# A DLRM tower over 128-sample tiles: two buffers for the turned embeddings, and a new order of the work inside a tile

## The chip, the cores and the metric

One core of one Trainium2 chip runs the whole program. The metric is the device time of one execution in microseconds (us); 0.5% is about what a measurement of this kernel can tell from no change. TensorE (PE) does the matrix products and also turns (transposes) blocks, VectorE (DVE) and ScalarE (ACT) move and compute elementwise, GpSimd (POOL) issues the gathers, SyncE (SP) issues the plain transfers.

## The reference, cut to what matters

```python
# ids: [2048, 32]; 32 tables of 1000, 1250 or 12500 rows x 256, float32
e = jnp.stack([tbl_0[ids[:, 0]], ..., tbl_31[ids[:, 31]]], axis=1)   # [2048, 32, 256]
dots = jnp.einsum('bnd,bmd->bnm', e, e)
z = dots[:, iu, ju]                                  # the 496 pairs i < j
h = jnp.concatenate([z, dense_ctx], axis=1)          # 496 + 16 = 512 features
h = jnp.maximum(h @ W_top1 + b_top1, 0.0)            # 512 -> 512
h = jnp.maximum(h @ W_top2 + b_top2, 0.0)            # 512 -> 256
y = h @ W_top3                                       # 256 -> 1
```

## The kernel before

2048 samples are 16 tiles of 128. The loop over tiles is unrolled; one tile passes through four stages.

**Rows of the tables.** 27 of the 32 fields (29 in tile 0) are fetched by indirect gathers that POOL issues, one gather for one field of one tile (128 rows of 1 KB, line 339). They come in 8 units of 3 or 4 fields, into 8 buffers `rows`. A gather for a buffer may be issued when PE has turned what lay in it, which is the same unit of the tile before. The other 5 fields (3 in tile 0, the "hot" ones, from tables of 1000 rows) are not gathered. Their tables lie in SBUF as three bf16 parts each (`parts`), and PE looks rows up by multiplying with a one-hot matrix (line 378, 48 products for each field). The one-hot matrices are made by DVE (line 510) in two bursts of 8 instructions for each tile, one for 3 fields (384 columns) and one for 2 (256 columns).

**Turning.** PE turns a gathered unit (line 362) into one of two PSUM buffers (`ring_ps`); lookups write into the same ring, 3 fields in one use and 2 in the next. DVE moves half of each ring use and ACT the other half into `turned` in SBUF (line 501). There is one buffer `turned`, so nothing of tile t can be moved into it before the pairwise products of tile t-1 are done.

**Products and tower.** The pairwise products (line 397, `dots`) come in 8 pieces d0 to d7. DVE transposes their result (529), DVE and ACT pick the 496 pairs into `picked` (273), PE turns these (409), and three layers follow (418, 429, 436), with ACT and DVE between them (604, 609, 614, 543).

**Start.** The five hot tables come in 10 halves of 500 KB, issued by SP (291) into three buffers `loaded`. ACT and DVE split each half into its three parts (592, 516, 594, 518). One split stands behind each unit moved in tile 0, two behind the last one. DVE first waits for all row numbers (552), then makes the one-hot matrices, then does the first split.

The order on PE is written out by hand in `schedule`: c is a unit turned, l a lookup, d a piece of products, f the turning of the picked pairs, 1, 2, 3 the layers. For tiles 2 to 15 it reads

```python
order = "d0 l0 d1 d2 l1 d3 d4 2 l2 d5 d6 l3 3 d7 l4 c0 c1 f c2 c3 c4 c5 c6 c7 1"
```

Here d is the products of the tile before; f and 1 are of the tile before too, 2 and 3 of the one before that. DVE and ACT run through the uses of the ring in the same order (`ring_uses`), with their other work placed between.

## Time and profile before

| | |
|---|---|
| median of 3 runs | 652.69 us (652.69, 652.69, 654.97) |
| the profiled execution, device time | 654.57 us |
| its span, first to last instruction | 652.3 us |
| PE busy | 538.7 us, 83% of the span |
| POOL busy / DVE busy / ACT busy | 443.1 / 224.3 / 153.6 us |
| gathers | 434 |
| mean granted TensorE clock | 0.987 of full speed |

How to read it: the profiled execution took 2.27 us more than its span, and 1.88 us more than the median run. "Busy" counts instructions that execute; the 0.3 us between two gathers in which POOL waits for nothing that the profile shows ("issue") is not in POOL's 443.1 us. The program has a start of some 75 us (tables, tile 0), a middle of tiles that are all alike, and an end of some 40 us (products and tower of the last two tiles).

### The profile page before, as it was taken

To read this page: it belongs to the slowest core of one execution; us is meant where nothing else is said; L and a number is where in the kernel's file an instruction comes from. 1 tells how busy PE (TensorE), PEld (TensorE's weight loads), DVE (VectorE), ACT (ScalarE), POOL (GpSimd) and SP (SyncE) were. 2 spreads that over 40 slices of the span, in tenths; PEclk is the share of its full clock that TensorE was granted. 3 is DMA by queue.
4 is the path that set the end of the run, shared out by engine and by line. 5 is a ranking of instruction groups with operands and counts; after the bars stand their busy time and mean duration, and the time that the engine had idled before them with its cause. 6 is when DMAs were issued, how large, how long until landed. Compare 5 with 4: busy or idle time off the path is not lost.

```text
span 652.3 us, 29068 instructions
## 1 busy us (share of the span) xinstructions
PE 538.7 (83%) x13701; PEld 504.7 (77%) x13701; DVE 224.3 (34%) x512; ACT 153.6 (24%) x308; POOL 443.1 (68%) x441
## 2 busy tenths in 40 slices
PE   1147479989899898989898998889999898989976
PEld 0036378879788888979798888778889898878975
DVE  0465615070613407070513306070422407070311
ACT  1064304031221304031221304031220404031221
POOL 6777605777777777777777777757777777777400
PEclk9999699999999999999999999999999999999997
DMA  5565712333333333333333333333333333323200
GB/s 153 174 164 195 241 45 71 109 114 109 111 108 112 101 109 107 109 110 108 111 108 113 107 109 104 109 100 108 106 110 111 106 110 111 109 84 108 76 4 2
DMA packets 27299, 71.01 MB, mean 109 GB/s; under 512 B 9638, under 2 KB 9786, under 8 KB 27052
## 3 DMA queue, kind: packets, MB, share of 16 engines
q0 software_dynamic: 20832, 56.91, 30.9%
q1 hardware_dynamic: 6348, 12.24, 5.2%
q8 instruction: 108, 1.77, 1.2%
q14 instruction: 11, 0.09, 0.0%
HBM read 69.11 MB, written 0.01 MB: 106 GB/s over the span
## 4 chain that ended last, share of the span: by engine, by line
PE 65%; DVE 19%; DMA 8%; issue 7%; ACT 1%; SPq 0%; DVEq 0%
PE ring_ps L378 27%; PE dots_ps L397 14%; DVE one_hot L510 11%; PE ring_ps L362 8%; PE feat_ps L418 8%; PE hid_ps L429 5%; DVE turned L501 3%; DMA ids_all<-in_ids 3%; DMA loaded<-in_table 3%; DVE squares L529 3%; DMA ends<-in_W_top 2%; PE hid_ps L436 1%; DVE picked L273 1%; DVE parts L518 1%; DVE loaded L516 1%
## 5 line engine op out<-in xcount | busy, mean ns | idle before, releaser
L339 POOL DMA_INDIRECT rows<-in_table,rows_all x434 | 442.3, 1019 | 169.3 <-issue 126.1
L378 PE MATMUL ring_ps<-one_hot,parts 125*128 125x128 bf16 x3744 | 227.5, 222 | 9.4 <-issue 5.2
L378 PEld LDWEIGHTS ring_ps<-one_hot,parts 125*128 125x128 bf16 x3744 | 215.1, 99 | 13.5 <-issue 10.6
L362 PE MATMUL ring_ps<-ident,rows 128*128 128x128 f32 x868 | 111.9, 282 | 75.1 <-DVE turned L501 58.7
L362 PEld LDWEIGHTS ring_ps<-ident,rows 128*128 128x128 f32 x868 | 98.2, 145 | 84.8 <-issue 81.7
L501 ACT COPY turned<-ring_ps 128x384 f32<-128x384 f32 (+2 forms) x159 | 91.8, 602 | 177.3 <-PE dots_ps L397 134.4
L397 PE MATMUL dots_ps<-turned 128*32 128x32 f32 x8192 | 111.7, 200 | 18.2 <-issue 16.0
L543 DVE COPY y_row<-hid_ps 1x128 f32<-1x128 f32 x16 | 6.3, 392 | 345.8 <-PE hid_ps L436 345.8
L397 PEld LDWEIGHTS dots_ps<-turned 128*32 128x32 f32 x8192 | 93.5, 110 | 34.4 <-issue 23.7
L501 DVE COPY turned<-ring_ps 128x384 f32<-128x384 f32 (+2 forms) x159 | 94.9, 620 | 15.0 <-PE ring_ps L362 8.9
L510 DVE TENSOR_SCALAR one_hot<-hot_ids,row_no 125x384 bf16<-125x384 int32 (+1 forms) x248 | 79.2, 387 | 13.9 <-PE ring_ps L378 13.9
L418 PE MATMUL feat_ps<-feats,w_sb 128*128 128x128 f32 x480 | 56.1, 275 | 0.0
L418 PEld LDWEIGHTS feat_ps<-feats,w_sb 128*128 128x128 f32 x480 | 54.8, 192 | 0.0
L614 ACT ACTIVATE hid<-hid_ps,ends_sb 128x128 f32<-128x128 f32 x30 | 9.4, 363 | 163.7 <-PE hid_ps L429 163.7
L429 PE MATMUL hid_ps<-hid,w_sb 128*128 128x128 f32 x240 | 30.8, 282 | 0.0
L429 PEld LDWEIGHTS hid_ps<-hid,w_sb 128*128 128x128 f32 x240 | 27.9, 192 | 0.6
L609 ACT ACTIVATE hid<-feat_ps,b_sb 128x128 f32<-128x128 f32 x60 | 17.1, 368 | 46.4 <-PE feat_ps L418 46.4
L529 DVE STREAM_TRANSPOSE squares<-dots_ps 128x512 f32<-128x512 f32 x32 | 20.7, 680 | 3.0 <-PE dots_ps L397 3.0
L594 ACT CAST parts<-loaded 125x1024 bf16<-125x1024 f32 x10 | 10.4, 1045 | 36.2 <-DVE loaded L516 36.2
L273 ACT COPY picked<-squares 128x240 f32<-128x240 f32 x16 | 6.5, 405 | 52.1 <-DVE squares L529 52.1
L518 DVE TENSOR_TENSOR parts<-loaded,parts 125x1024 bf16<-125x1024 f32 x10 | 12.6, 1264 | 11.1 <-ACT parts L594 11.1
L516 DVE TENSOR_TENSOR loaded<-loaded,parts 125x1024 f32<-125x1024 f32 x10 | 12.2, 1216 | 4.8 <-ACT parts L592 4.8
(36 smaller groups left out, 80.8 us busy)
## 6 DMA issues: line engine op xcount, KB each, us to landing
rows<-in_table,rows_all POOLq DMA_INDIRECT x434
loaded<-in_table SPq DMA_DIRECT2D x10, 500.0 KB
hot_ids<-in_ids SPq DMA_DIRECT2D x16, 312.5 KB
w_sb<-in_W_top SPq DMA_DIRECT2D x1, 1024.0 KB, 15.8
w_sb<-in_W_top SPq DMA_DIRECT2D x1, 512.0 KB, 9.0
out<-y_row SPq DMA_DIRECT2D x16, 0.5 KB
ids_all<-in_ids SPq DMA_DIRECT2D x1, 240.0 KB, 21.4
dense_sb<-in_dense_ctx SPq DMA_DIRECT2D x1, 128.0 KB, 11.7
```

The lines of the kernel that those rows point to most:

```text
L339: pool.indirect_dma_start(rows[n % UNITS][:, a, :], None, table, bass.IndirectOffsetOnAxis(ap=rows_all[:, t, f:f + 1], axis=0),).then_inc( ...
L362: last = pe.transpose(ring_ps[use % RING][:, c, a, :], rows[k][:, a, c * P:(c + 1) * P], ident[:])
L378: last = pe.matmul(ring_ps[use % RING][:, c, h - slots[0], :], parts[:, x, h, v, c * P:(c + 1) * P], one_hot[:, v, h, :], start=(v == 0 an ...
L397: last = pe.matmul(dots_ps[q * SQ:(q + 1) * SQ, g, :], x, x, start=(c == 0), stop=(c == DC - 1))
L418: last = pe.matmul(hid1_ps[:, m, :], w1_sb[:, c, m * P:(m + 1) * P], feats[:, c, :], start=(c == 0), stop=(c == FC - 1))
L429: last = pe.matmul(hid2_ps[:, m, :], w2_sb[:, c, m * P:(m + 1) * P], hid1[:, c, :], start=(c == 0), stop=(c == C1 - 1))
L501: copy(turned[:, c, :, slots[0]:slots[-1] + 1], ring_ps[use % RING][:, c, 0:len(slots), :].rearrange("p f s -> p s f")).then_inc(ring_move ...
L510: last = dve.tensor_scalar(one_hot[:, v, h[0]:h[-1] + 1, :], hot_ids[t % 2][:, h[0]:h[-1] + 1, :], row_no[:, v:v + 1], None, ALU.is_equal)
L516: dve.tensor_tensor(loaded[j % LOADED][:], loaded[j % LOADED][:], part(0, j), ALU.subtract).then_inc(parts_made_dve, 1)
L518: dve.tensor_tensor(part(2, j), loaded[j % LOADED][:], part(1, j), ALU.subtract).then_inc(parts_made_dve, 1)
L529: dve.transpose(squares[:, rows_j.start * N:rows_j.stop * N].rearrange("p (j i) -> p j i", i=N), dots_ps[:, :, rows_j].rearrange("p s j -> ...
L609: act.activation(hid1[:, m, :], hid1_ps[:, m, :], ACT.Relu, bias=b1_sb[:, m:m + 1]).then_inc(hid1_moved, 1)
```

## The change

1. There are two buffers `turned`, and tile t uses `turned[t % 2]`. A tile's units may be moved while the products of the tile before still read the other buffer.
2. The order inside a tile is new. Turning, lookups, products and the layers alternate, each layer is cut by its 128-wide output blocks ("1.0" to "1.3", "2.0", "2.1"), and the tower runs one tile later than before: f, 1, 2 and 3 in period t belong to tile t-2. In period 1 the 8 pieces of products of tile 0 stand together at the head.
3. Every lookup is a ring use of its own: 13 uses in a tile, where there were 10. The one-hot matrix of a field is made anew right behind its lookup, in a burst of 8 instructions of 128 columns, five bursts for a tile where there were two.
4. The buffers `loaded` are gone: the table halves are loaded into the memory of `turned[1]`, which has room for 8, so SP waits with 2 of 10 loads where it waited with 7. The first unit of tile 1 is moved only when all splits are done.
5. Seven buffers `rows` where there were eight; unit n waits for unit n-7. Row numbers are computed in place in `ids_all`.
6. DVE waits for the row numbers of tiles 1 to 15, and makes the first one-hot matrices, behind the second unit of tile 0 and not at the very start. The small turning of `ends` (biases and last layer) goes behind period 1.

```diff
-HG = 3
-LOADED = 3
+LOADED = 8
...
+ROWS = 7
...
     if t == 0:
-        order = "c0 c1 c2 c3 c4 c5 l0 l1 l2 c6 c7"
+        order = "c0 c1 c2 c3 c4 c5 l0 c6 l1 c7 l2"
     elif t == 1:
-        order = "d0 l0 d1 d2 l1 d3 d4 l2 d5 d6 l3 d7 l4 c0 c1 f c2 c3 c4 c5 c6 c7 1"
+        order = "d0 d1 d2 d3 d4 d5 d6 d7 c0 l0 c1 l1 c2 c3 l2 c4 l3 c5 c6 l4 c7"
     elif t < n_tiles:
-        order = "d0 l0 d1 d2 l1 d3 d4 2 l2 d5 d6 l3 3 d7 l4 c0 c1 f c2 c3 c4 c5 c6 c7 1"
+        order = ("c0 d0 f l0 c1 d1 1.0 1.1 d2 c2 l1 d3 c3 1.2 1.3 d4 c4 l2 d5 c5 2.0 2.1 d6 "
+                 "c6 l3 d7 3 c7 l4")
     else:
-        order = "d0 d1 d2 2 d3 d4 d5 3 d6 d7"
+        order = "d0 f d1 1.0 d2 1.1 d3 1.2 d4 1.3 d5 2.0 d6 2.1 d7 3"
...
-        rows_all = sb("rows_all", [P, TILES, N], I32)
-        rows = [sb(f"rows{r}", [P, FG, D]) for r in range(UNITS)]
-        turned = sb("turned", [P, DC, P, N])
+        rows = [sb(f"rows{r}", [P, FG, D]) for r in range(ROWS)]
+        turned = [sb(f"turned{u}", [P, DC, P, N]) for u in range(2)]
...
-        loaded = [sb(f"loaded{u}", [VP, VH, D]) for u in range(LOADED)]
+
+        flat = turned[1][0:VP].rearrange("p c s f -> p (c s f)")
+        loaded = [flat[:, u * VH * D:(u + 1) * VH * D].rearrange("p (v d) -> p v d", d=D) for u in range(LOADED)]
...
-                if n >= UNITS:
-
-                    before = cold[n - UNITS]
+                if n >= ROWS:
+
+                    before = cold[n - ROWS]
                     pool.wait_ge(ring_ready, DC * (use_no[before[0], "c", before[1]] + 1))
...
             eng.wait_ge(ring_ready, DC * use + (1 + c))
-            if t and kind == "h" and k == 0:
-
-                eng.wait_ge(dots_ready, t)
-            copy(turned[:, c, :, slots[0]:slots[-1] + 1],
+            if use == uses_before(1):
+
+                eng.wait_ge((parts_made_act, parts_made_dve)[c], 2 * LOADS)
+            if t > 1 and use == uses_before(t):
+
+                eng.wait_ge(dots_ready, t - 1)
+            copy(turned[t % 2][:, c, :, slots[0]:slots[-1] + 1],
...
+                    if kind == "l" and t + 1 < TILES:
+
+                        dve.wait_ge(ring_ready, DC * use_no[t, "l", k] + DC)
+                        make_one_hot(t + 1, k, k + 1)
+                    if kind == "d" and (k + 1) * DG == SQ:
+                        square(t - 1)
+                    if kind == "3":
+                        move_y(t - 2)
+                    if t == 0 and kind == "c" and k == 1:
+                        dve.wait_ge(ids_landed[1], 16)
+                        dve.tensor_tensor(ids_all[:, 1:, :], ids_all[:, 1:, :], starts_of(TILES - 1), ALU.add).then_inc(rows_known, 1)
+                        dve.wait_ge(row_nos_made, 1)
+                        make_one_hot(0, 0, hots(0))
+                        make_one_hot(1, hots(0), HOT)
```

PE in the middle of the program, before: from the units turned of one tile into the products of it (`ident,rows` is turning, `one_hot,parts` a lookup, `turned` products, `ident,picked` f, `feats,w_sb` layer 1, `hid,w_sb` layer 2).

```order
L362 MATMUL ring_ps<-ident,rows 128x128 x16
L409 MATMUL feat_ps<-ident,picked 128x128 x4
L362 MATMUL ring_ps<-ident,rows 128x128 x38
L418 MATMUL feat_ps<-feats,w_sb 128x128 x16
L397 MATMUL dots_ps<-turned 32x32 x32
L378 MATMUL ring_ps<-one_hot,parts 128x128 x48
L397 MATMUL dots_ps<-turned 32x32 x64
L378 MATMUL ring_ps<-one_hot,parts 128x128 x48
L397 MATMUL dots_ps<-turned 32x32 x64
L429 MATMUL hid_ps<-hid,w_sb 128x128 x8
L378 MATMUL ring_ps<-one_hot,parts 128x128 x48
L397 MATMUL dots_ps<-turned 32x32 x64
```

PE at the head of a middle tile's period, now:

```order
L349 MATMUL ring_ps<-ident,rows 128x128 x8
L380 MATMUL dots_ps<-turned 32x32 x32
L392 MATMUL feat_ps<-ident,picked 128x128 x4
L362 MATMUL ring_ps<-one_hot,parts 128x128 x48
L349 MATMUL ring_ps<-ident,rows 128x128 x8
L380 MATMUL dots_ps<-turned 32x32 x32
L401 MATMUL feat_ps<-feats,w_sb 128x128 x8
L380 MATMUL dots_ps<-turned 32x32 x32
L349 MATMUL ring_ps<-ident,rows 128x128 x8
L362 MATMUL ring_ps<-one_hot,parts 128x128 x48
L380 MATMUL dots_ps<-turned 32x32 x32
L349 MATMUL ring_ps<-ident,rows 128x128 x6
```

The 54 turns that stood in one block, with f inside it, are now dealt out one unit at a time, and products stand in pieces of 32 (here counted before they are issued as two passes).

DVE in a middle tile, before: the y copy, the two bursts for the one-hot matrices, the transposes of the products, and moves of ring uses between.

```order
L543 COPY y_row<-hid_ps 1x4x32
L510 TENSOR_SCALAR one_hot<-hot_ids,row_no 125x384 x8
L501 COPY turned<-ring_ps 128x128x3
L529 STREAM_TRANSPOSE squares<-dots_ps 128x512 x2
L535 COPY picked<-dense_sb 128x16
L273 COPY picked<-squares 128x256
L501 COPY turned<-ring_ps 128x128x2
L501 COPY turned<-ring_ps 128x128x4 x2
L510 TENSOR_SCALAR one_hot<-hot_ids,row_no 125x256 x8
```

DVE in the last third of a middle tile, now:

```order
L494 TENSOR_SCALAR one_hot<-hot_ids,row_no 125x128 x8
L486 COPY turned<-ring_ps 128x128x3 x2
L486 COPY turned<-ring_ps 128x128
L494 TENSOR_SCALAR one_hot<-hot_ids,row_no 125x128 x8
L512 STREAM_TRANSPOSE squares<-dots_ps 128x512 x2
L518 COPY picked<-dense_sb 128x16
L265 COPY picked<-squares 128x256
L526 COPY y_row<-hid_ps 1x4x32
L486 COPY turned<-ring_ps 128x128x3
L486 COPY turned<-ring_ps 128x128
L494 TENSOR_SCALAR one_hot<-hot_ids,row_no 125x128 x8
```

Each burst of 128 columns follows the move of its lookup; the transposes, the picked pairs and the y copy now stand between the fourth burst and the move of the last unit.

## Rows read from the trace of the kernel before

**Rows 1.** The page: engines; the group of gathers.

```profile
PE 538.7 (83%) x13701; PEld 504.7 (77%) x13701; DVE 224.3 (34%) x512; ACT 153.6 (24%) x308; POOL 443.1 (68%) x441
L339 POOL DMA_INDIRECT rows<-in_table,rows_all x434 | 442.3, 1019 | 169.3 <-issue 126.1
```

**Rows 2.** Busy time by stretch: from:to, length, PE, PEld, DVE, ACT, POOL, clock, DMA.

```profile
74.87:101.06 26.19, 21.88 (x755) 20.70 (x755) 8.06 (x17) 3.06 (x5) 2.87 (x2) 0.92 0.31 107
316.69:353.38 36.69, 33.00 (x870) 31.20 (x863) 12.27 (x32) 8.21 (x18) 28.02 (x28) 1.00 0.39 111
625.80:640.60 14.80, 7.73 (x533) 7.10 (x532) 2.02 (x5) 2.16 (x7) 0.00 (x0) 0.94 0.02 4
```

**Rows 3.** Waits of PE, 133.7 to 613.07 us (13 tiles): us in total, times, longest.

```profile
PE ring_ps L362 <- DVE turned L501: 32.8, 31, 1.6
PE dots_ps L397 <- issue: 7.0, 11, 2.0
PE ring_ps L378 <- issue: 3.5, 7, 0.9
```

**Rows 4.** Groups on PE in one tile, 316.69 to 353.38 us: busy, mean ns | idle before.

```profile
L397 PE MATMUL dots_ps<-turned 128*32 128x32 f32 x520 | 7.0, 200 | 0.3 <-issue 0.2
L362 PE MATMUL ring_ps<-ident,rows 128*128 128x128 f32 x54 | 6.6, 274 | 2.5 <-DVE turned L501 2.3
L418 PE MATMUL feat_ps<-feats,w_sb 128*128 128x128 f32 x32 | 3.7, 275 | 0.0
L429 PE MATMUL hid_ps<-hid,w_sb 128*128 128x128 f32 x16 | 2.1, 282 | 0.0
L409 PE MATMUL feat_ps<-ident,picked 128*128 128x128 f32 x4 | 0.6, 272 | 0.0
L436 PE MATMUL hid_ps<-hid,ends_sb 128*1 128x128 f32 x4 | 0.6, 271 | 0.0
```

**Rows 5.** Timeline, POOL and DVE: start, length, what, [idle before].

```profile
102.18 0.94 POOL L339 DMA_INDIRECT rows<-in_table,rows_all  x1 [23.86 <-PE ring_ps L362]
352.26 0.94 POOL L339 DMA_INDIRECT rows<-in_table,rows_all  x1 [0.30 <-issue]
353.14 2.69 DVE L510 TENSOR_SCALAR one_hot<-hot_ids,row_no 125x384 bf16<-125x384 int32 x8
353.50 3.15 POOL L339 DMA_INDIRECT rows<-in_table,rows_all  x1 [0.30 <-issue]
356.22 1.29 DVE L529 STREAM_TRANSPOSE squares<-dots_ps 128x512 f32<-128x512 f32 x2
357.77 0.94 POOL L339 DMA_INDIRECT rows<-in_table,rows_all  x1 [1.12 <-PE ring_ps L362]
```

**Rows 6.** Timeline, the tile's other burst (first row), one instruction in it (third).

```profile
359.82 2.31 DVE L510 TENSOR_SCALAR one_hot<-hot_ids,row_no 125x256 bf16<-125x256 int32 x8
360.27 0.96 POOL L339 DMA_INDIRECT rows<-in_table,rows_all  x1 [0.30 <-issue]
360.85 0.49 DVE L510 TENSOR_SCALAR one_hot<-hot_ids,row_no 125x256 bf16<-125x256 int32 x1
```

**Rows 7.** Timeline of the start: row numbers, first casts of table halves, first products.

```profile
24.60 0.66 DVE L552 CUSTOM_DVE_ANT_0 rows_all<-starts_sb,ids_all 128x960 uint16<-128x960 uint16 x1 [21.06 <-DMA ids_all<-in_ids]
47.74 1.04 ACT L592 CAST parts<-loaded 125x1024 bf16<-125x1024 f32 x1 [1.48 <-DMA loaded<-in_table]
53.08 1.05 ACT L592 CAST parts<-loaded 125x1024 bf16<-125x1024 f32 x1 [1.34 <-DMA loaded<-in_table]
56.50 1.27 DVE L518 TENSOR_TENSOR parts<-loaded,parts 125x1024 bf16<-125x1024 f32 x1 [1.11 <-ACT parts L594]
74.87 1.14 PE L397 MATMUL dots_ps<-turned 128*32 128x32 f32 x64
```

**Rows 8.** Timeline of PE at the end: the last products, the last tower's first turn.

```profile
637.83 0.98 PE L397 MATMUL dots_ps<-turned 128*32 128x32 f32 x91 [2.06 <-issue]
640.66 1.12 PE L446 MATMUL ring_ps<-ident,picked 128*128 128x128 f32 x4 [1.85 <-ACT picked L273]
```

More of the change, by code:

```diff
@@ L138, in dlrm_tower @@
     assert all(table_rows[f] == V for f in fields[:HOT])
-    uses = [(t, kind, k) for t in range(TILES) for kind, k in ring_uses(t, TILES, N)]
+    uses = [(t, kind, k) for t in range(TILES) for kind, k in schedule(t, TILES) if kind in "cl"]
     use_no = {use: n for n, use in enumerate(uses)}
-    cold = [(t, k) for t in range(TILES) for k in range(len(units(t, "c", N)))]
+    cold = [(t, k) for t in range(TILES) for k in range(UNITS)]
     cold_no = {unit: n for n, unit in enumerate(cold)}
-    assert all(max(map(len, units(t, "c", N))) <= FG for t in range(TILES))
-    USES = UNITS + -(-HOT // HG)
+    assert all(max(map(len, units(t, N))) <= FG for t in range(TILES))
+    one_hots = [(0, h) for h in range(hots(0))] + [(1, h) for h in range(hots(0), HOT)]
+    one_hots += [(t + 1, k) for t, kind, k in uses if kind == "l" and t + 1 < TILES]
     def uses_before(t):
@@ L155, in landed_count, with fields_of @@
     def landed_count(n):
-        return 16 * sum(len(units(t, "c", N)[k]) for t, k in cold[n % UNITS:n + 1:UNITS])
+        return 16 * sum(len(units(t, N)[k]) for t, k in cold[n % ROWS:n + 1:ROWS])
+    def fields_of(t, kind, k):
+        return units(t, N)[k] if kind == "c" else range(k, k + 1)
     with ExitStack() as ctx:
@@ L223, in dlrm_tower @@
         one_hot_made = sem("one_hot_made")
[L224 removed]
+        rows_landed = [sem(f"rows_landed{r}") for r in range(ROWS)]
         ring_ready = sem("ring_ready")
@@ L240, in dlrm_tower, with made_by @@
         y_stored = [sem(f"y_stored{u}") for u in range(2)]
-        hot_parts = [(t, k) for t in range(TILES) for k in range(len(units(t, "h", N)))]
-        def made_by(t, k):
-            return hot_parts.index((t, k)) + 1
+        def made_by(t, h):
+            return one_hots.index((t, h)) + 1
         def table_of(j):
@@ L311, in _ @@
                 if t + 2 < TILES:
-                    sp.wait_ge(one_hot_made, made_by(t, len(units(t, "h", N)) - 1))
+                    sp.wait_ge(one_hot_made, max(made_by(t, h) for h in range(hots(t))))
                     load_hot_ids(t + 2)
```

224 lines of the change are left out of this document (93 added, 131 removed).

## The prediction

> **What bounds the kernel now.** I read the busy table of the page first. PE is busy 83% of the span and POOL 68%, but POOL's figure leaves out 126.1 us of "issue" [rows 1]: a gather of 0.94 us is followed by 0.30 us of nothing, so gathers cannot come closer than 1.25 us [rows 5]. 27 of them make 33.75 us for a tile. Then I read one middle tile as a window: it is 36.69 us long and PE is busy in 33.00 of them [rows 2]. So three lengths lie close together: PE's own work 33.0, POOL's stream 33.75, and the period 36.7. Third, the waits of PE over 13 such tiles: 32.8 us for DVE's moves out of the ring and 7.0 + 3.5 us of "issue" [rows 3], which is 2.5 and 0.8 us a tile. The reader is to see that no wait of PE for gathered rows is among them. PE is the bound in the middle, with stalls: it turns 27 fields in one block, and the two ring buffers cannot be emptied as fast, since DVE has a burst of one-hot instructions in the midst of that block. POOL waits a little for PE in turn (1.12 us) [rows 5], and it once stands still for 23.86 us [rows 5], since tile 1 is turned only when all products of tile 0 are done. Fourth, the two ends: products begin at 74.87 us [rows 7], and the last ones end at 638.81 [rows 8].
>
> **The change, part by part.** I add up PE's path stage by stage, in span time, and hold it against POOL's.
>
> *Start.* The table halves come 5.34 us apart (casts at 47.74 and 53.08, each behind a wait for the transfer) [rows 7]: they are bound by transfer, not by the three buffers, and room for eight doesn't make them come denser. It makes them come sooner: seven of ten are issued today only when a split has freed a buffer, and the first split ends late because DVE waits for row numbers until 24.60 [rows 7]. Now they queue at once. Row numbers land as before at 24.6, one hot-id transfer (312 KB, 3.3 us at that rate) is ahead, then seven halves: 24.6 + 3.3 + 7 x 5.34 = 65.3. A split ends 4.7 us after its cast began (53.08 to 56.50 + 1.27) [rows 7], the last lookup's move adds 0.3: products of tile 0 start at 70.3 instead of 74.87. Bounds: about 66 if the transfers go faster, because DVE then has seven splits of some 4.4 us after the one-hots that end near 31; 75 if the queue gains nothing.
>
> *Tile 0's products and tile 1.* Before, this stage held those products and five lookups, 26.19 us with its stalls and its spell of low clock [rows 2]; the 54 turns of tile 1 (6.6 us) [rows 4] now stand in it too: 32.8. Period 2 starts at 70.3 + 32.8 = 103.1. Cutting layers 1 and 2 up and dealing lookups to five ring uses adds no product; PE's instruction counts stay.
>
> *The 14 middle periods.* The wait for moves (2.5 us) goes: between two turned units there is now always a lookup, products or a layer, so a ring buffer has at least 2 us to be emptied, against moves of under 0.75 us. What is late next? I went along DVE's order. Only one place is tight: behind the fourth lookup DVE has its move, a burst, the two transposes (1.29) [rows 5], three small copies and the move of the last unit, about 4.6 us; PE has a piece of products, layer 3, the last unit and the last lookup, about 4.7, before it needs that ring buffer. So 0 to 0.5 us there. The "issue" waits (0.8 us) stand behind long runs of products, which are many short instructions; runs are now half as long, so I take 0 to 0.8. A burst of 8 took 2.69 us for 384 columns and 2.31 for 256 [rows 5, 6]; for 128 I estimate 1.7, five make 8.5 where two made 5.0. DVE goes from 12.3 [rows 2] to about 16 us a tile, no bound. Feature turning and layers run a tile late, and their waits on ACT lie behind a lookup each. I take 33.0 + 0.5 = 33.5 a period, bounds 33.0 and 34.5. 14 x 33.5 = 469.0, so the last period starts at 572.1.
>
> *End.* Products and the whole tower of tile 14: 7.0 + 0.6 + 3.7 + 2.1 + 0.6 = 14.0 [rows 4]. Today's last products run against issue waits of about 5 us in 14.80 [rows 2, 8]; layer pieces between them leave less, I take 2, bounds 0 and 5.3. From the last product to the end it stays 652.3 - 638.8 = 13.5. Sum: 572.1 + 16.0 + 13.5 = 601.6 us of span.
>
> *POOL's path.* By 70 us POOL has issued 53 gathers (29 of tile 0, 24 of tile 1); the next waits until the first unit of tile 1 is turned, which is behind tile 0's products, near 82. That replaces the 23.86 us by some 11. The other 381 take 381 x 1.25 = 476, to 558; landing, last unit and last lookup some 6.5, then the end's 29.5: 594. PE's path is later by 7 us, half a microsecond a tile. Seven buffers instead of eight cost nothing while units are turned evenly.
>
> *The one-hot bursts against the gathers.* This is what decides whether that half microsecond holds. A gather that fell on a 384-column burst took 3.15 instead of 0.94 us and ended 0.82 us after the burst [rows 5]; so it was in 12 of the 13 middle tiles, 2.2 us each on average, and in the 13th POOL was idle. A gather in a 256-column burst took its normal 0.96 us and one DVE instruction was stretched to 0.49 instead [rows 6]; so in all 14 bursts. Cost for a 128-column burst: between 0 and about 1.4 us (the same share of 1.7). The nearer row is the narrower burst, and its instructions leave more room between them, so I take 0, which also takes away today's 2.2 us a tile.
>
> The Trainium skill ("SBUF — State Buffer", section "Who interferes with whom") speaks against this part: a Vector instruction that uses both port pairs and a GpSimd instruction exclude each other for the whole instruction, and who issues first wins. By that rule a gather loses at most one short DVE instruction at each clash, an estimate of up to 2 us a tile with five bursts, and the sum would be about 624. That would be the first rival below. The trace agrees with it in part: the narrow burst shows POOL winning a clash and one instruction put off [rows 6], but the wide burst holds POOL for eight instructions, not for one [rows 5].
>
> **The rivals.** *Some bursts hold POOL* (1.4 us for one in five, 2.8 for two): POOL becomes the bound, 594 + 15 x 2.1 = 626. For it: 12 of 13 wide bursts. Against: rows 6. *Every burst holds POOL, and the kernel gets slower*: 5 x 1.4 = 7 us a tile, 594 + 105 = 699. It decides from (652.3 - 594) / 15 = 3.9 us a tile on, three bursts of five. For it: twice and a half as many bursts as now, each behind a lookup, when POOL is sure to be issuing. Against: no narrow burst ever held it. *The stalls come back elsewhere*: DVE is late at the tight place by 1 us, issue waits stay at 0.8, the halves land no earlier: 33.0 + 2.3 a period and 4.6 at the start, 601.6 + 14 x 1.8 + 4.6 = 631. Against: the tight place is one of thirteen ring uses.
>
> **How the numbers follow.** The profiled execution took 654.57 us for a span of 652.3; the sum is 601.6, that is 50.7 less, and the median of the runs, 652.69, becomes 602. Ledger: about 46 from the middle (36.8 to 33.5 a tile), 5 from the start, little from the end. Chances: this 0.58, some bursts hold 0.22, stalls elsewhere 0.11, every burst holds 0.09. The forecast's own range is 589 (POOL's bound with a faster start) to 616 (34.5 a period); to leave out no more than 2 in 10 it goes up to 632, over most of the second and third case. 0.5% is about what a measurement here can tell from no change: faster 0.88, same 0.03, slower 0.09.
>
> **What would show it.** Right: middle periods of 33 to 34 us with waits of PE for DVE under 0.5 us; no gather over 1.2 us beside a one-hot burst; products of tile 0 from 66 to 72 us; one stop of POOL near 70, of about 11 us; no wait of PE for rows. Wrong: PE waiting for gathered rows in the middle with gathers of 2 to 3 us (the bursts hold), PE waiting for moves at the head of each period (the tight place), or a period near 35 with neither, which would mean that PE's 33.0 us do not pack as tightly as the window says.

## The result, and the profile after

The changed kernel took 601.68 us (median of 4 runs, 600.93 to 603.41) where the kernel before took 652.69 in the same comparison: a ratio of 0.922, with a 95% interval of 0.918 to 0.925. The profiled execution took 600.93 us, its span is 598.7.

The page of the changed kernel: the engines (busy, share of the span, instructions), and the group of gathers (busy, mean ns | idle time before them). They answer to [rows 1].

```profile
PE 538.8 (90%) x13701; PEld 505.5 (84%) x13701; DVE 283.8 (47%) x911; ACT 170.6 (28%) x355; POOL 420.1 (70%) x441
L331 POOL DMA_INDIRECT rows<-in_table,ids_all x434 | 419.3, 966 | 144.8 <-issue 120.9
```

PE has the same instructions and the same busy time as before (538.7 us); what went is its idle time. DVE is busy 59.5 us longer (50 of them in the one-hot instructions, five narrow bursts a tile instead of two wide ones), and this costs nothing: it is still idle half of the time. POOL lost 23 us of busy time with the same 434 gathers: a gather now takes 966 ns on average, before 1019.

The stretches of the changed kernel: from:to, length, PE, PEld, DVE, ACT, POOL, clock, DMA share, GB/s. In order: the products of tile 0, the rest of tile 1's period, the 14 middle periods, the last products with the tower of tile 14, the tower of tile 15.

```profile
70.33:84.51 14.18, 7.95 (x512) 7.44 (x512) 1.49 (x8) 0.00 (x0) 4.45 (x5) 0.50 0.49 136
84.51:107.84 23.33, 21.32 (x303) 20.64 (x296) 14.52 (x52) 6.27 (x13) 15.91 (x17) 0.94 0.30 88
107.84:572.80 464.96, 462.28 (x12069) 435.73 (x12068) 225.44 (x778) 131.18 (x295) 346.90 (x365) 1.00 0.40 115
572.80:587.23 14.43, 13.09 (x564) 11.60 (x564) 0.00 (x0) 2.93 (x9) 0.00 (x0) 1.00 0.02 5
587.23:598.70 11.47, 7.48 (x61) 6.38 (x60) 3.07 (x8) 2.61 (x7) 0.00 (x0) 1.00 0.01 2
```

The third row is the result: 14 periods in 464.96 us, 33.21 each, of which PE is busy 33.02. Before, a middle tile took 36.69 with the same 33.00 of work [rows 2]. In the first row PE is busy in 8 of 14 us, at half of its clock. All waits of PE in the 14 middle periods (us in total, times, longest), against 32.8 + 7.0 + 3.5 in 13 tiles before [rows 3]:

```profile
PE ring_ps L349 <- DMA rows<-in_table,ids_all: 2.1, 5, 0.5
PE dots_ps L380 <- DVE turned L486: 0.4, 1, 0.4
```

### The profile page after: what moved, and what is told of

It reads as the page before. It is cut to its first block, busy times and chain, and to the rows that moved or that the text cites. A ratio compares the mean times of both kernels' runs of the same rounds, so it can differ in the third digit from the quotient of the medians.

```text
span 598.7 us, 29606 instructions
## 1 busy us (share of the span) xinstructions
PE 538.8 (90%) x13701; PEld 505.5 (84%) x13701; DVE 283.8 (47%) x911; ACT 170.6 (28%) x355; POOL 420.1 (70%) x441
## 3 DMA queue, kind: packets, MB, share of 16 engines
q0 software_dynamic: 20832, 56.91, 33.5%
## 4 chain that ended last, share of the span: by engine, by line
PE 72%; DMA 11%; POOL 7%; issue 4%; SPq 2%; DVE 2%; ACT 1%; POOLq 0%
PE ring_ps L362 28%; PE dots_ps L380 15%; PE ring_ps L349 14%; PE feat_ps L401 9%; DMA turned<-in_table 8%; POOL rows L331 7%; PE hid_ps L415 3%; DMA rows<-in_table,ids_all 3%; PE feat_ps L392 1%; SPq L291 1%; DVE one_hot L494 1%; PE hid_ps L423 1%; SPq L283 1%; SPq L276 0%; PE ring_ps L440 0%
## 5 line engine op out<-in xcount | busy, mean ns | idle before, releaser
L331 POOL DMA_INDIRECT rows<-in_table,ids_all x434 | 419.3, 966 | 144.8 <-issue 120.9
L362 PEld LDWEIGHTS ring_ps<-one_hot,parts 125*128 125x128 bf16 x3744 | 220.7, 99 | 10.8 <-issue 7.5
L486 ACT COPY turned<-ring_ps 128x128 f32<-128x128 f32 (+2 forms) x206 | 108.1, 526 | 327.2 <-PE ring_ps L349 165.1
L486 DVE COPY turned<-ring_ps 128x128 f32<-128x128 f32 (+2 forms) x206 | 107.2, 527 | 186.0 <-PE ring_ps L349 117.5
L494 DVE TENSOR_SCALAR one_hot<-hot_ids,row_no 125x128 bf16<-125x128 int32 (+2 forms) x600 | 129.4, 304 | 60.8 <-PE ring_ps L362 59.8
L349 PE MATMUL ring_ps<-ident,rows 128*128 128x128 f32 x868 | 127.2, 289 | 31.8 <-DMA rows<-in_table,ids_all 31.7
L499 DVE TENSOR_TENSOR turned<-turned,parts 125x1024 f32<-125x1024 f32 x10 | 12.2, 1221 | 15.6 <-ACT parts L571 15.6
L501 DVE TENSOR_TENSOR parts<-turned,parts 125x1024 bf16<-125x1024 f32 x10 | 12.7, 1268 | 11.1 <-ACT parts L573 11.1
L571 ACT CAST parts<-turned 125x1024 bf16<-125x1024 f32 x10 | 10.4, 1045 | 21.9 <-DMA turned<-in_table 21.9
L573 ACT CAST parts<-turned 125x1024 bf16<-125x1024 f32 x10 | 10.4, 1045 | 13.5 <-DVE turned L499 13.5
L583 ACT COPY feats<-feat_ps 128x512 f32<-128x512 f32 x15 | 8.8, 585 | 11.1 <-PE feat_ps L392 11.1
```

Source lines behind the costliest of these rows:

```text
L331: pool.indirect_dma_start(rows[n % ROWS][:, a, :], None, table, bass.IndirectOffsetOnAxis(ap=ids_all[:, t, f:f + 1], axis=0),).then_inc(ro ...
L349: last = pe.transpose(ring_ps[use % RING][:, c, a, :], rows[n % ROWS][:, a, c * P:(c + 1) * P], ident[:])
L362: last = pe.matmul(ring_ps[use % RING][:, c, 0, :], parts[:, x, h, v, c * P:(c + 1) * P], one_hot[:, v, h, :], start=(v == 0 and x == 0), ...
L486: copy(turned[t % 2][:, c, :, slots[0]:slots[-1] + 1], ring_ps[use % RING][:, c, 0:len(slots), :].rearrange("p f s -> p s f")).then_inc(ri ...
L494: last = dve.tensor_scalar(one_hot[:, v, h:end, :], hot_ids[t % 2][:, h:end, :], row_no[:, v:v + 1], None, ALU.is_equal)
L499: dve.tensor_tensor(loaded[j % LOADED], loaded[j % LOADED], part(0, j), ALU.subtract).then_inc(parts_made_dve, 1)
```

## The experiments

All ratios are to the kernel before, measured on the same chip; its medians there were 652 to 656 us.

### A burst as wide as before, in a place of its own

The prediction took away the hold of gathers by the one-hot bursts because the new bursts are narrow. Here they are as wide as before, 384 and 256 columns, behind the third and the fifth lookup.

```diff
-                        dve.wait_ge(ring_ready, DC * use_no[t, "l", k] + DC)
-                        make_one_hot(t + 1, k, k + 1)
+                        if k == 2 or k == 4:
+                            dve.wait_ge(ring_ready, DC * use_no[t, "l", k] + DC)
+                            make_one_hot(t + 1, 0 if k == 2 else 3, k + 1)
```

> The changed kernel with the one-hot matrices made in two bursts a tile, 384 columns behind the third lookup and 256 behind the fifth, as wide as in the kernel before. Theory that a wide burst holds the gathers whatever stands beside it: one gather of about 3.2 us in each tile, POOL becomes the bound at 33.75 + 2.2 us a tile, PE waits for gathered rows, time about 631 (622 to 635). Rival, that the hold came from what stood beside that burst before (the y store and the hot-id transfer right behind it): all gathers 0.95 to 1.1 us, time 602 (600 to 604).

Measured: 603.5 us, ratio 0.924 (0.919 to 0.930). The theory that a wide burst holds gathers wherever it stands (631 us) fell; the time is the rival's (602), whose reason is tested below. One of its 384-column bursts and the gathers beside it (timeline of DVE and POOL: start, length, what, [idle before]):

```profile
295.46 2.79 DVE L494 TENSOR_SCALAR one_hot<-hot_ids,row_no 125x384 bf16<-125x384 int32 x8 [0.96 <-PE ring_ps L362]
296.39 1.02 POOL L331 DMA_INDIRECT rows<-in_table,ids_all  x1 [0.31 <-issue]
297.71 1.01 POOL L331 DMA_INDIRECT rows<-in_table,ids_all  x1 [0.30 <-issue]
```

No gather after 100 us took more than 1.08 us, beside either kind of burst; the burst was stretched instead (2.73 to 2.94, against 2.69). So width alone is not what held the gathers before.

### The same burst right behind the y copy

In the kernel before, the 384-column burst stood right behind the small copy of y. Here it is put there again (and taken out behind the third lookup, from tile 2 on); nothing else is changed against the last run.

```diff
                     if kind == "3":
                         move_y(t - 2)
+                    if kind == "3" and t + 1 < TILES:
+                        dve.wait_ge(ring_ready, DC * use_no[t, "l", 2] + DC)
+                        make_one_hot(t + 1, 0, 3)
```

> The changed kernel with the 384-column one-hot burst right behind the y copy, where the kernel before had it (the y store and the hot-id transfer start beside it); the 256-column burst stays behind the last lookup. Behind the third lookup the same burst held no gather. Theory that the place makes the hold: gathers of about 3 us that end with the burst in nearly every tile, POOL the bound, time 626 (618 to 636). Rival, that the hold belongs to something else in the kernel before: gathers 0.95 to 1.1 us, and the burst only delays the last unit's move by about 1 us a tile, time 602 to 616.

Measured: 644.5 us, ratio 0.984 (0.975 to 0.992): the place of one burst is worth 41 us. The hold is back, and a second one is behind the 256-column burst, which the expectation did not have; so the time lies above its 618 to 636 (timeline of DVE and POOL):

```profile
316.55 0.37 DVE L526 COPY y_row<-hid_ps 1x128 f32<-1x128 f32 x1
316.60 2.98 POOL L331 DMA_INDIRECT rows<-in_table,ids_all  x1 [0.30 <-issue]
316.77 2.69 DVE L494 TENSOR_SCALAR one_hot<-hot_ids,row_no 125x384 bf16<-125x384 int32 x8
319.89 2.46 POOL L331 DMA_INDIRECT rows<-in_table,ids_all  x1 [0.30 <-issue]
320.06 2.16 DVE L494 TENSOR_SCALAR one_hot<-hot_ids,row_no 125x256 bf16<-125x256 int32 x8
```

Both gathers end 0.12 to 0.13 us after the end of a burst. The first is held in 13 of 13 tiles, the second in 11. Where the second is not held, it began 0.52 us into its burst; where it is held, 0.17 us before it. With [rows 5 and 6] read again by this, the 256-column burst of the kernel before also had its gathers begin 0.42 us or more into it, or 0.51 us or more ahead of it, so those 14 cases said nothing on width.

### The same burst ahead of the y copy

Three things stand close together there: a burst that follows other DVE work without a gap, the y copy, and two transfers that SP issues behind the y copy (the store of y and the next row numbers of the hot fields). Here the wide burst goes between the copies of the picked pairs and the y copy (again taken out behind the third lookup, from tile 2 on).

```diff
+                    if kind == "3" and t + 1 < TILES:
+                        dve.wait_ge(ring_ready, DC * use_no[t, "l", 2] + DC)
+                        make_one_hot(t + 1, 0, 3)
                     if kind == "3":
                         move_y(t - 2)
```

> The changed kernel with a burst of 384 columns for fields 0 to 2 right behind the copies of the picked pairs and ahead of the y copy, and a burst of 256 behind the fifth lookup. As in the run with the wide burst behind the y copy the burst starts without a gap behind other DVE instructions; but the store of y and the transfer of the hot row numbers, which wait for the y copy, are now issued only when the burst is over. Theory A (a burst that starts without a gap behind other DVE work holds a gather): gathers of 2.5 to 3.5 us in most middle tiles, 635 to 645 us. Theory B (the two transfers issued while the burst runs are needed for the hold): no gather over 1.2 us beside the burst of 384 columns, PE waits for DVE's moves by some 0.5 us a tile at the tight place only, 605 to 616 us. Gathers held by the burst of 256 alone would speak for A.

Measured: 621.6 us, ratio 0.949 (0.941 to 0.957), between the two expectations. Timeline of DVE and POOL:

```profile
310.13 2.85 DVE L494 TENSOR_SCALAR one_hot<-hot_ids,row_no 125x384 bf16<-125x384 int32 x8
311.46 1.02 POOL L331 DMA_INDIRECT rows<-in_table,ids_all  x1 [0.30 <-issue]
312.90 0.36 DVE L526 COPY y_row<-hid_ps 1x128 f32<-1x128 f32 x1
313.78 2.16 DVE L494 TENSOR_SCALAR one_hot<-hot_ids,row_no 125x256 bf16<-125x256 int32 x8
314.11 2.64 POOL L331 DMA_INDIRECT rows<-in_table,ids_all  x1 [0.31 <-issue]
```

The 384-column burst starts without a gap behind other work and holds nothing, in 13 of 13 tiles: Theory A fell. The 256-column burst, which stands behind the y copy, holds a gather in 11 of 13. It stands behind the y copy, but not right behind it: two moves out of the ring are between. This fitted Theory B, since the transfers now run beside that one.

### One transfer moved, then the other

Both kernels start from the wide burst right behind the y copy. In the first SP issues the hot row numbers some 8 us later, in the second the store of y.

```diff
                if t + 2 < TILES:
                    sp.wait_ge(one_hot_made, max(made_by(t, h) for h in range(hots(t))))
+                    if t > 1:
+                        sp.wait_ge(ring_ready, DC * use_no[t + 1, "l", 0] + DC)
                     load_hot_ids(t + 2)
```

```diff
                 if t:
+                    if t + 2 < TILES:
+                        sp.wait_ge(ring_ready, DC * use_no[t + 2, "l", 0] + DC)
                     sp.dma_start(out[(t - 1) * P:t * P, :] ..., y_row[(t - 1) % 2][:])
```

(The second kernel also issues the row numbers ahead of this wait instead of behind it.)

> The run with the wide burst right behind the y copy (644.5 us, gathers of 2.94 to 3.55 us in 13 tiles and of 2.46 behind the second burst), with one thing changed: from tile 2 on SP issues the transfer of the hot row numbers (312.5 KB) behind the first lookup of the next period instead of behind the store of y, some 10 us later; it is needed another 20 us later. The store of y stays where it was. Theory T (the transfer under way beside wide instructions that follow each other without a gap is what holds a gather): no gather over 1.2 us beside either burst, 605 to 618 us, as PE still waits for DVE at the place where the burst stands. Theory Y (the y copy, or the store of y, ahead of the burst is what matters): gathers of 2.9 us again, 635 to 648 us.

> The same run with the other of the two transfers moved: the 0.5 KB store of y is issued behind the first lookup of the next period, and the transfer of the hot row numbers right behind the y copy, beside the burst, as before. Theory T (the transfer of 312.5 KB): gathers of 2.9 us again in most of the 13 tiles, 635 to 648 us. If the store of y were the cause: no gather over 1.2 us, 605 to 618 us. If gathers are held here and in the run with the other transfer moved, the y copy itself, the one instruction that stands ahead of both, is left.

Measured: 643.7 us, ratio 0.987 (0.981 to 0.994), and 643.9 us, ratio 0.988 (0.979 to 0.996). Timeline of POOL, DVE and SP, first of the kernel with the row numbers later, then of the one with the store of y later:

```profile
318.00 3.53 POOL L333 DMA_INDIRECT rows<-in_table,ids_all  x1 [0.30 <-issue]
326.43 0.26 SPq L276 DMA_DIRECT2D hot_ids<-in_ids  x1
```

```profile
315.96 2.97 POOL L334 DMA_INDIRECT rows<-in_table,ids_all  x1 [0.30 <-issue]
316.12 2.69 DVE L497 TENSOR_SCALAR one_hot<-hot_ids,row_no 125x384 bf16<-125x384 int32 x8
324.50 0.24 SPq L312 DMA_DIRECT2D out<-y_row  x1
```

In both the first gather is held in 13 of 13 tiles, with the moved transfer issued only 8 us after it began. So neither transfer by itself is needed for the hold; that either of the two is enough stays possible. Apart from them the y copy is left, a copy out of one partition of PSUM that stands ahead of every burst that held, with no idle time of DVE in between. A run with both transfers moved was not made, nor one without the y copy, so this is not shown.

One more candidate can be read from the traces: each 256-column burst that held stands right behind a move out of the ring, which also reads PSUM. In the start, before the first y copy, the kernel with the wide burst right behind the y copy has a 384-column burst in that position (timeline of DVE and POOL):

```profile
69.16 0.36 DVE L486 COPY turned<-ring_ps 128x128 f32<-128x128 f32 x1
69.23 0.98 POOL L331 DMA_INDIRECT rows<-in_table,ids_all  x1 [0.30 <-issue]
69.37 2.70 DVE L494 TENSOR_SCALAR one_hot<-hot_ids,row_no 125x384 bf16<-125x384 int32 x8
```

The gather begins 0.14 us before the burst, as many of the held ones do, and is not held (0.98 us). The same burst in the start of four other kernels of this group (the wide burst in a place of its own, ahead of the y copy, and the two with a transfer moved) agrees, with 0.98 us each. So a move out of the ring right ahead of a wide burst is not enough.

### Narrow bursts in the kernel before

The counterpart: the kernel before, its bursts in their old places, but 24 and 16 instructions of 128 columns.

```diff
-                for v in range(VC):
-                    last = dve.tensor_scalar(one_hot[:, v, h[0]:h[-1] + 1, :], ...)
+                for a in h:
+                    for v in range(VC):
+                        last = dve.tensor_scalar(one_hot[:, v, a:a + 1, :], ...)
```

> The kernel before with its one-hot matrices made field by field: 24 instructions of 128 columns where 8 of 384 stood (an estimate of 3 x 1.66 = 5.0 us for 2.69) and 16 where 8 of 256 stood (3.3 for 2.31), in the same two places. Reason of the prediction (narrow instructions leave room, so the width decides): no gather over 1.2 us beside either burst. Place decides: the gather behind the y copy is held again, in most of the 13 tiles, for up to the 5.0 us of the burst. The time doesn't tell them apart by itself, since PE waits for the moves behind the longer burst in both: 665 to 680 us when no gather is held, 675 to 700 when it is.

Measured: 700.9 us, ratio 1.070 (1.060 to 1.081). Timeline of DVE and POOL:

```profile
294.22 4.78 DVE L511 TENSOR_SCALAR one_hot<-hot_ids,row_no 125x128 bf16<-125x128 int32 x24
294.50 1.07 POOL L339 DMA_INDIRECT rows<-in_table,rows_all  x1 [0.30 <-issue]
```

Right behind the y copy, in the same place, no gather was held: in five of the middle tiles one began between 0.2 us before and 0.4 us after the start of the burst, and took 0.94 to 1.07 us. The longest gather beside any of these bursts took 1.46. So in that place narrow instructions do let POOL through, as the prediction had it. The time is 21 us above the upper end of its own case: between 110 and 560 us PE waits 50.1 us for DVE's moves, where it waited 30.3 before, because the burst of 4.8 us stands inside the block of turned units. This is the wait that the new order takes away, seen from its other side. It is only half of the loss. The window of one period:

```profile
294.04:334.06 40.02, 34.72 (x881) 32.75 (x868) 15.33 (x56) 8.38 (x18) 26.41 (x29) 0.96 0.35 101
```

Against [rows 2] it is 3.3 us longer, of which PE's busy time takes 1.7: the granted clock, 1.00 in a middle tile before, has a mean of 0.96 here, with waits of PE of up to 2.4 us. The expectation had not counted the clock.

### The new order without its dealing out: turning in one block

Two buffers and everything else as changed, but the 8 units are turned in one block at the end of a period.

```diff
-        order = ("c0 d0 f l0 c1 d1 1.0 1.1 d2 c2 l1 d3 c3 1.2 1.3 d4 c4 l2 d5 c5 2.0 2.1 d6 "
-                 "c6 l3 d7 3 c7 l4")
+        order = ("d0 f l0 d1 1.0 1.1 d2 l1 d3 1.2 1.3 d4 l2 d5 2.0 2.1 d6 l3 d7 3 l4 "
+                 "c0 c1 c2 c3 c4 c5 c6 c7")
```

> The changed kernel with the two turned buffers and all cut layers kept, but the 8 units of a middle tile turned in one block at the end of its period, as before. Theory that the new order, not the second buffer, took the waits away: PE waits again for the moves out of the ring, about 2 us a tile (one-hot burst ahead of the first move, then units one behind the other), period 35 to 35.5, time 629 (620 to 636). Rival, that the second buffer is what counts: time 602 to 606.

Measured: 634.3 us, ratio 0.968 (0.960 to 0.976). Waits of PE between 110 and 560 us:

```profile
PE ring_ps L349 <- DVE turned L486: 8.5, 12, 0.7
PE dots_ps L380 <- DVE turned L486: 7.4, 12, 0.6
```

The wait for the moves is back, once in the block and once behind it, and a period is 35.4 us long (POOL's stops at the head of two blocks end at 315.33 and 350.74). That is 2.2 us more than in the changed kernel; the two waits make 1.3 of it. So everything in the change except dealing out the turns (the second buffer, the start, the narrow bursts, the cut layers) is worth some 20 us against the 654.3 of the kernel before in this comparison, and dealing them out some 30 on top of it, by the two ratios. What the second buffer is worth alone was not run.

### The products of a tile in one run

Here the 8 pieces of products stand together at the head of a middle period, as they do in period 1 of the changed kernel.

```diff
-        order = ("c0 d0 f l0 c1 d1 1.0 1.1 d2 c2 l1 d3 c3 1.2 1.3 d4 c4 l2 d5 c5 2.0 2.1 d6 "
-                 "c6 l3 d7 3 c7 l4")
+        order = ("c0 d0 d1 d2 d3 d4 d5 d6 d7 f l0 c1 1.0 1.1 c2 l1 c3 1.2 1.3 c4 l2 c5 2.0 2.1 "
+                 "c6 l3 3 c7 l4")
```

> The changed kernel with the 8 pieces of products of a middle tile in one run behind the first unit. Theory that PE waits for its own instructions behind long runs of short ones: about 5 us a tile as at the end of the kernel before (14.80 us long, 7.73 busy), period near 38, time 665 (640 to 680). Rival, that those waits belonged to the slow start and to a lone end: under 1 us a tile, time 602 to 615.

Measured: 709.4 us, ratio 1.083 (1.073 to 1.092): right in direction, 44 us beyond the size. Timeline of PE at the head of one period, and the window of one period:

```profile
314.92 3.40 PE L380 MATMUL dots_ps<-turned 128*32 128x32 f32 x217
319.84 1.87 PE L380 MATMUL dots_ps<-turned 128*32 128x32 f32 x128 [1.52 <-issue]
323.56 2.17 PE L380 MATMUL dots_ps<-turned 128*32 128x32 f32 x128 [1.86 <-issue]
327.02 0.76 PE L380 MATMUL dots_ps<-turned 128*32 128x32 f32 x39 [1.29 <-issue]
328.62 4.27 PE L362 MATMUL ring_ps<-one_hot,parts 125*128 125x128 bf16 x48
```

```profile
300.00:341.00 41.00, 35.98 (x868) 34.18 (x867) 17.06 (x61) 9.19 (x21) 26.06 (x28) 0.88 0.35 99
```

Each run of 512 short matmuls stops three times, for 4.7 us in all, and the profile names nothing that releases it ("issue"; more on this in the last section). The clock falls as well, to a mean of 0.88 of full speed over this stretch, and the lookup behind the run takes 4.27 us where it takes 2.85 at full clock. A period is 40.7 us long (the turns of the picked pairs begin at 327.71 and 368.45). The expectation had not counted the clock.

### Period 1 dealt out too

Period 1 of the changed kernel still has such a run. Here tile 0's products stand between the turns and lookups of tile 1. Since a unit of tile 1 is then the first to be moved into the memory where the table halves lay, each engine that moves it waits for the splits of both.

```diff
-        order = "d0 d1 d2 d3 d4 d5 d6 d7 c0 l0 c1 l1 c2 c3 l2 c4 l3 c5 c6 l4 c7"
+        order = "c0 d0 l0 c1 d1 c2 d2 l1 c3 d3 c4 d4 l2 d5 c5 l3 d6 c6 d7 c7 l4"
...
-                eng.wait_ge((parts_made_act, parts_made_dve)[c], 2 * LOADS)
+                eng.wait_ge(parts_made_act, 2 * LOADS)
+                eng.wait_ge(parts_made_dve, 2 * LOADS)
```

> The changed kernel with the 8 pieces of tile 0's products dealt out among tile 1's turns and lookups, where they stand in one run now; nothing else moves. Theory: the 6.2 us in which PE waits for its own instructions in that run go, and POOL's stop of 10.8 us shrinks to 2 or less since the first unit of tile 1 is turned at once; period 2 begins near 103 instead of 107.84, time 597 (594 to 600). Rival, that the low clock of that stage costs the time and not the run: the lookups then run at the low clock in place of the products, period 2 begins at 106 to 108, time 600 to 602.

Measured: 591.3 us (median of 6 runs, 590.1 to 593.3), ratio 0.906 (0.903 to 0.909). It is the fastest kernel of this study, 10 us below the changed one. Timeline of PE at the head of period 1, the window of that period, and the waits of PE in the 14 middle periods:

```profile
70.63 1.08 PE L380 MATMUL dots_ps<-turned 128*32 128x32 f32 x64 [7.18 <-DVE turned L487]
71.64 4.64 PE L362 MATMUL ring_ps<-one_hot,parts 125*128 125x128 bf16 x48
```

```profile
70.63:98.37 27.74, 27.74 (x800) 26.13 (x800) 16.01 (x58) 6.29 (x13) 21.03 (x23) 0.91 0.50 142
```

```profile
PE ring_ps L349 <- DMA rows<-in_table,ids_all: 4.3, 9, 0.8
```

The time lies below the expected 594 to 600. PE is busy in all 27.74 us of the stage that took 37.5 in the changed kernel. Of the 9.8 us the theory had the stops, 6.2. The two waits for DVE's moves went too, 2.0, and 1.5 of busy time: the first unit of tile 1, which took 1.97 us in that stage of the changed kernel, is turned ahead of this window, in PE's idle time. The rival was right in one place: the lookup at 71.64 runs at the low clock, in 4.64 us. POOL's long stop is gone (the longest is 0.3 us), and yet PE waits a little more for rows than in the changed kernel (2.1 us): POOL's stream is now about as long as PE's path.

### Four buffers of rows

```diff
-ROWS = 7
+ROWS = 4
```

> The changed kernel with 4 buffers of gathered rows instead of 7. Theory that only POOL's stream as a whole counts: it must stop before tile 1 three units (9 gathers, 11 us) earlier, so its last gather ends near 577 instead of 565.6 and PE, which has 2 to 4 us in hand there now, waits for rows by the rest: time 610 (607 to 613), with no further loss in the middle. Rival, that the buffers are needed in every tile to even out the order: PE waits for rows in each period, time 620 or more.

Measured: 612.5 us, ratio 0.934 (0.928 to 0.940). The waits of PE from 107 to 583 us:

```profile
PE ring_ps L349 <- DMA rows<-in_table,ids_all: 13.1, 23, 1.1
```

With four buffers POOL has fewer gathers ahead when it stops in period 1, and PE is then held by POOL's stream: the last gather starts at 577.7 us, in the changed kernel at 564.7. This is the bound that the prediction put at 594 us for seven buffers, moved up until it showed.

### The two parts of the start

Three buffers for the table halves instead of eight, then the changed kernel with the wait for row numbers and the first one-hot matrices back ahead of the first split.

```diff
-LOADED = 8
+LOADED = 3
```

> The changed kernel with room for 3 table halves in the second turned buffer instead of 8. Theory of the prediction: the halves are bound by their transfers (5.3 to 5.4 us apart), and they came sooner only because the first split now ends near 14 us; with three places a place is free 5 us before its half is due. Products of tile 0 start at 70 to 72 us, time 602 (600 to 605). Rival, that room for eight is what brought them sooner: each of 7 halves again waits about 1 us or more for a split, products start at 77 or later, time 609 or more.

```diff
+            dve.wait_ge(ids_landed[1], 16)
+            dve.tensor_tensor(ids_all[:, 1:, :], ids_all[:, 1:, :], starts_of(TILES - 1), ALU.add).then_inc(rows_known, 1)
+            dve.wait_ge(row_nos_made, 1)
+            make_one_hot(0, 0, hots(0))
+            make_one_hot(1, hots(0), HOT)
```

(The same lines behind the second unit are taken out.)

> The changed kernel with VectorE's wait for the row numbers and its first one-hot matrices put back ahead of the first split, as before; room for 8 halves stays. Theory: the first split starts at 31 instead of 10.6, three splits of 4.1 us move behind that, and although all halves have landed VectorE's own chain of ten splits then sets the start: products of tile 0 near 77, time 608 (605 to 611). Rival, that the transfers alone set the start and VectorE has slack: products at 70 to 71, time 602.

Measured: 602.2 us, ratio 0.922 (0.918 to 0.926), and 604.2 us, ratio 0.925 (0.921 to 0.929). The products of tile 0 begin at 70.80 and 74.10 us (70.33 in the changed kernel). Room for eight halves brings half a microsecond: the halves are bound by transfer. The early first split brings 3.8, less than expected (products near 77 and 605 to 611 us without it); of these only 2 us arrive at period 2 (109.80 against 107.84), since the run of products behind it stopped for 4.7 us instead of 6.2.

## Why the prediction was right, and where its terms were off

**Start: right.** Products of tile 0 were put at 70.3 and began at 70.33. Two casts of table halves on ACT and the products on PE, in the changed kernel (timeline):

```profile
49.30 1.05 ACT L571 CAST parts<-turned 125x1024 bf16<-125x1024 f32 x1 [1.53 <-DMA turned<-in_table]
65.31 1.04 ACT L571 CAST parts<-turned 125x1024 bf16<-125x1024 f32 x1 [0.92 <-DMA turned<-in_table]
70.33 2.44 PE L380 MATMUL dots_ps<-turned 128*32 128x32 f32 x144 [7.05 <-DVE turned L486]
75.68 1.93 PE L380 MATMUL dots_ps<-turned 128*32 128x32 f32 x128 [2.91 <-issue]
79.40 1.93 PE L380 MATMUL dots_ps<-turned 128*32 128x32 f32 x128 [1.79 <-issue]
82.86 1.73 PE L380 MATMUL dots_ps<-turned 128*32 128x32 f32 x112 [1.52 <-issue]
95.74 2.84 PE L362 MATMUL ring_ps<-one_hot,parts 125*128 125x128 bf16 x48 [0.99 <-DVE turned L486]
```

The last half waits for its transfer and is cast at 65.31; the prediction had 65.3. Which of two reasons was at work it had half right: not the eight buffers (3.8 us come from the early first split, 0.5 from the room).

**Tile 0's products and tile 1: too short by 4.7 us.** The term was 32.8, measured 37.5 (70.33 to 107.84). The step that failed took over the stalls of the stage before (4.3 us of idle [rows 2]). In the rows above PE stops three times in one run of products, 6.2 us, and waits about 1 us for DVE's moves twice (here at 95.74, once more at 104.26): 8.2 us of idle, where 4.3 were taken over. Its busy time is 29.3 against 28.5; the granted clock was 0.50 in the run, which is the level of 1.2 GHz, after an idle time of 7.05 us. The prediction did know that "issue" waits stand behind long runs of products, and it used this for the middle but not for the one place where the change makes the run longer. The run with the products of a middle tile together shows the same stops (4.7 us), and dealing out period 1 takes them away.

**Middle periods: right.** 33.5 was taken, 33.21 measured; 14 of them give 465.0 instead of 469.0. The waits for moves are gone, as said, and the tight place behind the fourth lookup cost 0 of its 0 to 0.5 us: no wait of PE for DVE stands there. The run with turning in one block shows that this came from the order. (The moves that were put at under 0.75 us took up to 0.82 in the kernel before; the sum does not use this.)

**End: too long by 3.6 us.** 16.0 + 13.5 was taken; it took 14.43 + 11.47. Among the last products 1.3 us of idle were left, where 2 were taken. The tail was taken over unchanged at 13.5, and this was the mis-sized term. Its first step, the four turns of the picked pairs, took 1.12 us before [rows 8] and takes 0.66 now (timeline of PE in the changed kernel):

```profile
589.08 0.66 PE L433 MATMUL ring_ps<-ident,picked 128*128 128x128 f32 x4 [1.23 <-ACT picked L265]
```

The tail of the kernel before, as a window (columns as in [rows 2]), had a granted clock of 0.75, behind products with stops of 2 us in them [rows 8]; the window of the changed kernel (587.23 to 598.70, above) has 1.00, behind products dealt among layers:

```profile
638.81:652.30 13.49, 9.17 (x57) 8.25 (x56) 2.79 (x7) 2.61 (x7) 0.00 (x0) 0.75 0.01 2
```

PE's busy time in the tail fell from 9.17 to 7.48 us, and this with layer 3 of tile 14 in it, which stood elsewhere before.

**POOL's path: right in kind.** One stop, for which 11 us were said (timeline of POOL and DVE in the changed kernel, and a burst in a middle tile):

```profile
86.76 0.94 POOL L331 DMA_INDIRECT rows<-in_table,ids_all  x1 [10.76 <-PE ring_ps L349]
294.13 1.66 DVE L494 TENSOR_SCALAR one_hot<-hot_ids,row_no 125x128 bf16<-125x128 int32 x8 [0.96 <-PE ring_ps L362]
294.70 0.94 POOL L331 DMA_INDIRECT rows<-in_table,ids_all  x1 [0.30 <-issue]
```

It ended at 86.76 instead of 82, because of the longer run of products. The remaining 381 gathers came every 1.26 us and the last one ended at 565.6, where 558 was said, and PE waited 2.1 us for rows in all, where none was said.

**The bursts: the value right, the reason half of one.** Taken was 0 us of hold, and no gather after 100 us took over 1.08 us beside a burst. The reason given was the width. The runs show more conditions than that: the gathers that were held for a whole burst met wide instructions (256 or 384 columns), behind the y copy with no idle time of DVE in between, and began from 0.31 us before the burst's start to 0.37 behind it. Narrow instructions in that place held nothing (five gathers), and wide ones elsewhere held nothing. The change removed both: its bursts are narrow, and after 100 us all 67 start out of an idle DVE, each behind its own lookup. By these runs either would have been enough. That the prediction's "more room between them" is what narrow instructions give a gather was not tested.

The Trainium skill ("SBUF — State Buffer", section "Who interferes with whom") has a Vector instruction that uses both port pairs and a GpSimd instruction exclude each other for the whole instruction, and whoever issues first wins; the estimate by it was 624 us. The trace of the changed kernel agrees with it in who gives way: the most lengthened instructions of its bursts (0.39 to 0.50 us, the median is 0.28) began 0.50 to 0.60 us after a gather did and ended 0.05 us after it. Bursts were stretched from 1.66 to at most 1.95 us, and at 0.3 us a burst this cost nothing on a DVE that is half idle. It does not agree with it in the hold of [rows 5], which lasts through eight instructions.

**The sum.** 70.33 + 37.51 + 464.96 + 25.90 = 598.7 against 601.6: +4.7 in the second term, -4.0 and -3.6 in the third and fourth. So the span came out 2.9 us shorter than the sum, by errors of both signs. The forecast put the median 0.4 us above the span, as in the kernel before, whose profiled execution took 1.9 us more than its median; now the median lies 3.0 above. That 601.68 lies within 0.4 us of the forecast of 602 is therefore luck.

## What to carry to other kernels

When PE's busy time in a window is the same before and after, the whole question is in what order its work stands: put between two uses of a small ring something that needs no ring, and the engine that empties it gets the time it needs. Apply the lesson to the first and last periods as well; here one run of short matmuls left in period 1 was worth another 10 us. A time without a stall may have two sufficient reasons, and only a run that takes one of them back shows whether the named one was at work.

## What the runs showed of the hardware that I had not expected

- A run of 512 short matmuls (128x32, 15 ns each when they flow: 128 in 1.93 us) stopped three times for 4.7 us with no wait that the profile names, while pieces of 64 between other work stopped hardly at all (no "issue" wait of PE in 14 middle periods).
- The DMA packets in the trace say what these stops most likely are. Queue 8, "instruction", moves 108 packets of 16 KB in the changed kernel; PE executes 27402 matmuls and weight loads in it, 254 for each packet. The stops of a run stand exactly 128 matmuls apart, which is 256 instructions with the weight loads. Packets landed at 74.14, 78.06 and 81.59 us, and PE went on at 75.68, 79.40 and 82.86. In the run with the products of a tile together all 45 such stops of over 0.8 us ended 1.18 to 1.60 us after a packet had landed, in the kernel before all 8 ended 1.25 to 1.62 after one. So PE seems to run out of instructions: 128 of these matmuls take 1.9 us, and in the run the packets landed 3.5 to 3.9 us apart. No run changed the loading, so this is read from the times alone.
- The granted clock was 0.50 (1.2 GHz) through 14 us of such a run, with an idle spell of 7.05 us ahead, and a mean of 0.88 over a period that contained one. What stands behind the run pays too: 4.27 us for a lookup of 2.85, and at least 1.7 us in the tail of the kernel before. In the kernel before with narrow bursts it had a mean of 0.96 over a period, with waits of up to 2.4 us in the block of turns.
- Eight DVE instructions of 384 columns held a gather through the whole burst (2.9 to 3.6 us instead of 0.95), in 13 of 13 tiles, when they stood right behind a one-partition copy out of PSUM; a burst of 384 columns ahead of that copy held none in 13. Bursts of 256 columns, with moves out of the ring between that copy and them, held a gather (some 2.5 to 2.7 us) in 11 of 13. Why is open: not the width alone, not a start without a gap alone, not a move out of PSUM right ahead alone, and neither of the two transfers alone.
- The y copy is not needed for every hold. In the start of the changed kernel nine gathers began 0.05 to 0.70 us into an fp32 subtraction of a split (L499, 125x1024, 1.2 us on average), took 1.34 to 2.00 us and ended 0.82 us after it. That is also how long behind the burst the gather of [rows 5] ended.
